# Attention and a 4-bit FFN on one core: projections joined to attention without a barrier, dequantisation respread

## Chip, core and metric

One core of a Trainium2 chip runs the whole layer as one program. The metric is the device time of that program in microseconds (us). Each matrix product of fp32 values is done in three TensorE passes on operands split into a high and a low part (high·high, low·high, high·low).

## What is computed

```python
def _L0_attn_ref(x, Wqkv, bqkv, Wo, bo):
    ...
    qkv = jnp.einsum('bsc,cf->bsf', x, Wqkv) + bqkv
    ...
    attn = jnp.einsum('bqd,bkd->bqk', q, k) * scale
    attn = jax.nn.softmax(attn, axis=-1)
    out = jnp.einsum('bqk,bkd->bqd', attn, v)
    return jnp.einsum('bqd,dc->bqc', out, Wo) + bo
...
    Wg = _dequant(gate_qweight, gate_scales, gate_qzeros, gate_g_idx)
    Wu = _dequant(up_qweight, up_scales, up_qzeros, up_g_idx)
    Wd = _dequant(down_qweight, down_scales, down_qzeros, down_g_idx)
    h = jax.nn.silu(xf @ Wg) * (xf @ Wu)
    out = h @ Wd
...
x = _layernorm(x + _L0_attn_ref(x, ...))
x = _layernorm(x + _L0_ffn_ref(x, ...))
```

There are 2048 tokens of 1024 values, one head of width 256, and an FFN of inner width 2752. `_dequant` takes a 4-bit value out of a word, subtracts a zero point and multiplies by a scale, group by group.

## The kernel before

**Projections** (`phase_qkv`). Tokens come in four chunks of 512. For each chunk PE makes q and k (128x512 matmuls, weights `a_w_hi`/`a_w_lo`) and then v (128x256 matmuls). ACT makes the high parts, DVE the low parts. The phase is a block of its own, and all engines meet at a barrier at its end (L290).

**Attention** (`Attention`). For each chunk c of queries PE makes four tiles of scores, t = 0 to 3, each four banks wide, into two halves of PSUM; so tile t = 2 waits until the exponentials of tile 0 are out. DVE takes the row maximum (L701), ACT the exponential (L636). Then 16 steps k follow: PE transposes probabilities (L764), ACT and DVE split them (`b_pt_hi` L651, `b_pt_lo` L682) and PE multiplies by v. DVE works in program order, and fillers stand between its `low` steps, at k = 5, 6, 9, 10, 13, 14. POOL adds the bias row `bo` to the residual tile x (`add_bo`, L600), computes 1/std (`rstd`), and forms sums of token tiles (`xe_sums`). SP loads Wo, bo and x right after the barrier. ACT and DVE split Wo, right after the exponentials and at k = 2 of chunk 0.

**Dequantisation** (`Dequant`). A unit is one 128-row piece of a weight matrix. POOL issues the load of its 4-bit words (`d_q`, L121) and an indirect gather of its scales and zero points (`d_sz`, L134). DVE does `mask` (L141), `centre` (L151, two inputs in SBUF) and `scale` (L158, the same). POOL stores the result to DRAM (L168, L172). `finish(u)` on POOL issues the load of unit u+2 once unit u is centred, waits until it is scaled, issues the gather of u+2 and stores u. 12 units are done beside the projections, then up to `UNITS_EARLY` = 29 beside attention as the fillers (`fill`), units 29 to 47 beside the first half of gate and up, the other 22 (of the down matrix) beside the second half.

**Gate and up** (`GateUp`). Two halves of 22 columns. A column loads a 1 MB block of weights, POOL forms four sums of its quadrants (L1010, L1014, L1018, L1027), ACT and DVE split each block (L991, L997), and PE does seven products of twelve matmuls in the order P5, P2, P7, P1, P6, P4, P3 (P1 and P6 of the next column come ahead of P4 and P3). DVE combines their results. In half 0 the 19 units stand in columns 1 to 10, two to a column (one in the first). A column's DVE masks both units at P1, and at P6 does the four operations centre, scale, centre, scale in a row. POOL's `finish` of these units stands between L1018 and L1027 two columns later. The `xe` work (loads, sums and stores of token tiles for the second half) follows in columns 12 to 16.

The down product ends the kernel. The order on each engine is written out by hand.

## Time and profile before

| | before |
|---|---|
| median of 3 runs | 1815.86 us (1812.75 to 1816.17) |
| the profiled execution | 1810.1 us, of which span 1808.3 us |
| PE busy | 1734.2 us, 96% |
| DVE, ACT, POOL busy | 60%, 32%, 32% |

The span runs from the first to the last instruction that the profiler saw. The share of one engine says how much of the span it worked; PE's idle time is 1808.3 − 1734.2 = 74.1 us in all, some of it at the very start and end. Beside idle time there is time in which PE runs at half its clock: the profile gives the granted clock of a stretch as a fraction.

### The profile page before, as it was taken

How to read it: one execution, taken by the hardware profiler on the slowest of the kernel's cores; microseconds unless marked ns; L12 is line 12 of the kernel's file. 1: busy time of each engine (PE TensorE's matmuls, PEld its weight loads, DVE VectorE, ACT ScalarE, POOL GpSimd, SP SyncE). 2: the span in 40 equal slices, each digit the busy share in tenths (PEclk: the TensorE clock that was granted, in tenths of full speed). 3: DMA queues.
4: the chain of work that ended last, by engine and by line, in shares of the span. 5: the costliest groups of instructions: out<-in, count | busy, mean ns of one | idle time of the engine just before them, and what ended most of it. 6: DMA issues, size and time to landing. Idle time of an engine off the chain costs nothing.

```text
span 1808.3 us, 21305 instructions
## 1 busy us (share of the span) xinstructions
PE 1734.2 (96%) x7944; PEld 1428.4 (79%) x7944; DVE 1084.0 (60%) x1472; ACT 577.5 (32%) x934; POOL 585.2 (32%) x597
## 2 busy tenths in 40 slices
PE   8996899978998999999999999999999999999997
PEld 7885778857887777878888888888888888888885
DVE  7564676755777776555667877777654324532332
ACT  4221342323522222223433333233242223323332
POOL 4233234662445655452234444454100000000111
PEclk9998999999999999999999999999999999999999
DMA  6655445584445555434424445344553336434344
GB/s 229 205 213 175 148 147 178 219 293 146 161 149 185 183 188 185 169 140 157 166 102 159 171 151 201 140 171 179 175 160 100 116 118 190 146 117 151 126 146 157
DMA packets 107398, 298.94 MB, mean 165 GB/s; under 512 B 13109, under 2 KB 13329, under 8 KB 100896
## 3 DMA queue, kind: packets, MB, share of 16 engines
q1 hardware_dynamic: 82944, 207.52, 32.7%
q0 software_dynamic: 23920, 86.91, 14.5%
q10 hardware_dynamic: 432, 3.15, 0.5%
q8 instruction: 64, 1.05, 0.2%
q14 instruction: 38, 0.31, 0.1%
HBM read 211.48 MB, written 86.32 MB: 165 GB/s over the span
## 4 chain that ended last, share of the span: by engine, by line
PE 70%; DMA 6%; DVE 5%; POOL 5%; issue 4%; ACT 1%; SPq 0%; DVEq 0%; ACTq 0%; POOLq 0%
PE ps L88 23%; PE ps L90 23%; PE ps L89 23%; DMA d_q<-q_gate 2%; DMA d_q<-q_up 2%; DVE d_val L151 1%; PE ps L1041 1%; PE ps L764 1%; DVE c_s L997 1%; DMA c_xe<-x_scratch 1%; DMA xe_scratch<-c_xe 1%; POOL w_in L168 1%; DMA x_scratch<-b_x 1%; POOL d_sz L134 1%; POOL b_x L600 1%
## 5 line engine op out<-in xcount | busy, mean ns | idle before, releaser
L1394 DVE TENSOR_TENSOR e_h<-e_h 128x512 fp32r<-128x512 f32 (+1 forms) x176 | 121.7, 691 | 274.8 <-ACT e_h L1389 274.7
L88 PE MATMUL ps<-c_T,c_s 128*128 128x512 f32 x680 | 268.2, 394 | 14.2 <-DVE c_s L997 14.2
L88 PE MATMUL ps<-e_w,e_h 128*128 128x512 f32 (+1 forms) x704 | 276.2, 392 | 0.0
L89 PE MATMUL ps<-e_w,e_h 128*128 128x512 f32 (+1 forms) x704 | 273.9, 389 | 0.0
L90 PE MATMUL ps<-e_w,e_h 128*128 128x512 f32 (+1 forms) x704 | 273.9, 389 | 0.0
L89 PE MATMUL ps<-c_T,c_s 128*128 128x512 f32 x680 | 266.6, 392 | 0.0
L90 PE MATMUL ps<-c_T,c_s 128*128 128x512 f32 x680 | 265.9, 391 | 0.0
L1389 ACT ACTIVATE e_h<-e_h 128x512 fp32r<-128x512 f32 (+1 forms) x176 | 111.1, 631 | 313.0 <-DMA e_h<-hs 307.0
L88 PE MATMUL ps<-c_B,c_s 128*128 128x512 f32 x528 | 207.4, 393 | 1.9 <-DVE c_s L997 1.9
L90 PE MATMUL ps<-c_B,c_s 128*128 128x512 f32 x528 | 206.4, 391 | 0.0
L89 PE MATMUL ps<-c_B,c_s 128*128 128x512 f32 x528 | 206.4, 391 | 0.0
L997 DVE TENSOR_TENSOR c_s<-c_sf,c_s 128x512 fp32r<-128x512 f32 x168 | 127.7, 760 | 95.3 <-ACT c_s L991 92.9
L991 ACT ACTIVATE c_s<-c_sf 128x512 fp32r<-128x512 f32 x168 | 105.9, 630 | 227.6 <-PE ps L90 199.6
L88 PEld LDWEIGHTS ps<-c_T,c_s 128*128 128x128 f32 x680 | 128.3, 189 | 45.2 <-DVE c_s L997 18.3
L472 POOL TENSOR_SCALAR e_var_eps<-e_mv 128x1 f32<-128x1 f32 x16 | 3.7, 228 | 492.8 <-DVE e_mv L1514 492.8
L88 PEld LDWEIGHTS ps<-e_w,e_h 128*128 128x128 f32 (+1 forms) x704 | 132.0, 187 | 34.4 <-issue 7.5
L997 DVE TENSOR_TENSOR c_s<-c_wf,c_s 128x512 fp32r<-128x512 f32 x130 | 121.8, 937 | 55.4 <-ACT c_s L991 53.9
L90 PEld LDWEIGHTS ps<-e_w,e_h 128*128 128x128 f32 (+1 forms) x704 | 132.0, 188 | 27.8
L89 PEld LDWEIGHTS ps<-e_w,e_h 128*128 128x128 f32 (+1 forms) x704 | 132.1, 188 | 26.9
L90 PEld LDWEIGHTS ps<-c_T,c_s 128*128 128x128 f32 x680 | 128.5, 189 | 27.2
L89 PEld LDWEIGHTS ps<-c_T,c_s 128*128 128x128 f32 x680 | 128.4, 189 | 26.4
L991 ACT ACTIVATE c_s<-c_wf 128x512 fp32r<-128x512 f32 x130 | 81.9, 630 | 161.8 <-PE ps L90 138.3
(157 smaller groups left out, 3061.0 us busy)
## 6 DMA issues: line engine op xcount, KB each, us to landing
c_wf<-w_in SPq DMA_DIRECT2D x42, 1024.0 KB, 7.0
e_h<-hs SPq DMA_DIRECT2D x168, 256.0 KB, 3.1
w_in<-d_val POOLq DMA_DIRECT2D x48, 448.0 KB, 8.1
hs<-c_h SPq DMA_DIRECT2D x84, 256.0 KB, 2.7
wd<-d_val POOLq DMA_DIRECT2D x22, 512.0 KB, 6.6
...
```

What stands on the lines that cost most here:

```text
L88: pe.matmul(out, lhs[0], rhs[0], start=first, stop=False, skip_group_check=chained)
L89: pe.matmul(out, lhs[0], rhs[1], start=False, stop=False, skip_group_check=chained)
L90: return pe.matmul(out, lhs[1], rhs[0], start=False, stop=last, skip_group_check=chained)
L134: pool.indirect_dma_start(out=out, out_offset=None, in_=self.d["table_" + name], in_offset=bass.IndirectOffsetOnAxis(ap=rows, axis=0)).the ...
L151: dve.tensor_tensor(out=self.val[u % 3][:, 0:width], in0=self.q[u % 2].bitcast(U8)[:, 0:width], in1=self.sz[u % 2].bitcast(U8)[:, at:at + ...
L168: eng.dma_start(self.d["w_in"][cut * 7:cut * 7 + 7, :, w, k, :].rearrange("j p n -> p j n"), val[:, 0:WIDE].rearrange("p (j n) -> p j n", ...
L600: pool.tensor_tensor(out=x[:, t, :], in0=x[:, t, :], in1=self.bo[:, :], op=ALU.add).then_inc(self.bo_added, 1)
L764: tr = pe.transpose(ps[:, self.pt_bank(k), t * P:(t + 1) * P], prob[:, t, k * P:(k + 1) * P], self.keep["ident"][:, :])
L991: act.activation(self.s_hl[b % 4][:, 0, :, :], src, ACT.Copy).then_inc(self.shi_done, 1)
L997: dve.tensor_tensor(self.s_hl[b % 4][:, 1, :, :], src, self.s_hl[b % 4][:, 0, :, :].bitcast(F32), ALU.subtract).then_inc(self.slo_done, 1)
L1389: act.activation(self.h[s][0:rows, 0, :], self.h[s].bitcast(F32)[0:rows, 1, :], ACT.Copy).then_inc(self.hhi_done, 1)
L1394: dve.tensor_tensor(self.h[s][0:rows, 1, :], self.h[s].bitcast(F32)[0:rows, 1, :], self.h[s].bitcast(F32)[0:rows, 0, :], ALU.subtract).the ...
```

## The change

1. `phase_qkv` becomes `projections`, a set of functions called ahead of attention's own in the same block: the barrier goes. The weights for q and k are loaded and split as 512 columns, and those for v as a separate 256 columns behind them.
2. Of the last chunk's value tiles, t = 2 and 3 are made behind the four score tiles of the first chunk of attention. PE waits for three exponentials first, then does these 48 matmuls of 128x256, and then the transposes. DVE does the first two value tiles ahead of units 10 and 11. SP's loads of Wo, bo and x now wait until the last value's low part is made. Wo is split at k = 8 (ACT) and k = 10 (DVE). On POOL `finish(12)` and `finish(13)` stand ahead of the first `add_bo`.
3. 32 units instead of 29 are early: fillers at k = 5, 6, 8, 9, 11, 12, 14, 15.
4. In half 0 of gate and up 16 units stand in 11 columns. The `xe` work stands one column later. In both halves the first unit of a column is masked at P2, centred at P7 and scaled at P1; a second one is masked at P1, centred at P6 and scaled at P3.

```diff
-UNITS_QKV, UNITS_EARLY = 12, 29
+UNITS_QKV, UNITS_EARLY = 12, 32
...
+    def sync(sp):
+        for k in range(KT):
+            sp.dma_start(x_f32[:, k, :], x_src[k][:, 0:CHUNK]).then_inc(x_in[k], 16)
+            sp.dma_start(w_f32[:, k, 0:2 * HEAD], w_src[k][:, 0:2 * HEAD]).then_inc(w_in[k], 16)
+        for k in range(KT):
+            sp.dma_start(w_f32[:, k, 2 * HEAD:3 * HEAD], w_src[k][:, 2 * HEAD:3 * HEAD]).then_inc(wv_in, 16)
...
+            last = c == CHUNKS - 1
+            if c and not last:
+                units(4 * (c - 1) + 2)
+            values(dve, c, range(TT // 2 if last else TT))
+            if last:
+                units(4 * (c - 1) + 2)
...
+    def late_vector(dve):
+        values(dve, CHUNKS - 1, range(TT // 2, TT))
...
+            if c < CHUNKS - 1:
+                value(pe, c, range(TT))
+            else:
+                value(pe, c, range(TT // 2))
+
+    def value_bank(c, t):
+        return 4 + t if c < CHUNKS - 1 or t < TT // 2 else t - 1
+
+    def value(pe, c, tiles):
+        for k in range(KT):
+            pe.wait_ge(wvlo_done, k + 1)
+            for t in tiles:
+                if k == 0 and c:
+                    pe.wait_ge(v_done, TT * (c - 1) + t + 1)
+                tok = slice(t * P, (t + 1) * P)
+                mm = three_pass(pe, ps[:, value_bank(c, t), 0:HEAD], (x_hi[:, k, tok], x_lo[:, k, tok]),
+                                (wv_hi[:, k, :], wv_lo[:, k, :]), k == 0, k == KT - 1)
+                if k == KT - 1:
+                    mm.then_inc(v_ready, 1)
+            if k < KT - 1:
+                mm.then_inc(x_used, 1)
+
+    def late_tensor(pe):
+
+        value(pe, CHUNKS - 1, range(TT // 2, TT))
...
+        sp.wait_ge(proj.q_out, 16 * CHUNKS)
+        sp.wait_ge(proj.vlo_done, NKEY)
         sp.dma_start(self.wo_f32[:, :, :], d["Wo"].rearrange("(h p) n -> p h n", p=P)).then_inc(self.wo_in, 16)
...
         u0 = UNITS_QKV
+        dq.finish(pool, u0, u0 + 2)
         pool.wait_ge(self.wo_in, 32)
         add_bo(0)
-        dq.finish(pool, u0, u0 + 7)
+        dq.finish(pool, u0 + 2, u0 + 8)
         rstd(0)
-        dq.finish(pool, u0 + 7, u0 + 10)
+        dq.finish(pool, u0 + 8, u0 + 12)
         add_bo(1)
-        dq.finish(pool, u0 + 10, u0 + 12)
+        dq.finish(pool, u0 + 12, u0 + 14)
         rstd(1)
-        dq.finish(pool, u0 + 12, u0 + 15)
+        dq.finish(pool, u0 + 14, u0 + 18)
         add_bo(2)
         for n in range(TT):
             self.xe_sums(pool, n, self.xe[n % 2])
-        dq.finish(pool, u0 + 15, UNITS_EARLY)
+            if n in (1, 2):
+                dq.finish(pool, u0 + 17 + n, u0 + 18 + n)
...
             if c == 0:
-                act.wait_ge(self.wo_in, 32)
-                for h in range(HT):
-                    act.activation(self.wo_hi[:, h, :], self.wo_f32[:, h, :], ACT.Copy).then_inc(self.wohi_done, 1)
+                proj.late_scalar(act)
...
+                if c == 0 and k == 8:
+                    act.wait_ge(self.wo_in, 32)
+                    for h in range(HT):
+                        act.activation(self.wo_hi[:, h, :], self.wo_f32[:, h, :], ACT.Copy).then_inc(self.wohi_done, 1)
...
-            if c:
+            if c == 0:
+                proj.late_vector(dve)
+            else:
                 for t in range(TT):
                     add(c - 1, t)
             for k in range(NKEY):
                 low(c, k)
-                if c == 0 and k == 2:
+                if c == 0 and k == 10:
                     for h in range(HT):
                         dve.wait_ge(self.wohi_done, h + 1)
                         dve.tensor_tensor(self.wo_lo[:, h, :], self.wo_f32[:, h, :], self.wo_hi[:, h, :].bitcast(F32),
                                           ALU.subtract).then_inc(self.wolo_done, 1)
                 elif c and 1 <= k < 1 + TT:
                     statistics(c - 1, k - 1)
-                elif c < CHUNKS - 1 and k in (5, 6, 9, 10, 13, 14):
+                elif c < CHUNKS - 1 and k in (5, 6, 8, 9, 11, 12, 14, 15):
...
+                if t == 0 and c == 0:
+                    pe.wait_ge(proj.qklo_done, 4 * CHUNKS)
+                if t == 1 and c == 0:
+                    pe.wait_ge(proj.v_done, NKEY - TT // 2)
...
-            if c:
+            if c == 0:
+                pe.wait_ge(self.exp_done, 3)
+                proj.late_tensor(pe)
...
+                if c == 0:
+                    pe.wait_ge(proj.vlo_done, k + 1)
...
-            more, columns = UNITS_IN - UNITS_EARLY, 10
+            more, columns = UNITS_IN - UNITS_EARLY, 11
...
+            if h == 0 and 14 <= j < 14 + TT:
+                attn.xe_store(sp, TT + j - 14, self.xe)
             if h == 0 and 13 <= j < 13 + TT:
-                attn.xe_store(sp, TT + j - 13, self.xe)
-            if h == 0 and 12 <= j < 12 + TT:
-                n = TT + j - 12
+                n = TT + j - 13
...
-            if h == 0 and 13 <= j < 13 + TT:
-                self.attn.xe_sums(pool, TT + j - 13, self.xe)
+            if h == 0 and 14 <= j < 14 + TT:
+                self.attn.xe_sums(pool, TT + j - 14, self.xe)
...
-            if name == "P1":
-                for u in self.units(h, jj % SLOTS - 1):
+            units = self.units(h, jj % SLOTS - (name in ("P1", "P6"))) if name else range(0)
+            for u in units[0:1]:
+                if name == "P2":
                     self.dq.mask(dve, u)
-            if name == "P6":
-                for u in self.units(h, jj % SLOTS - 1):
+                elif name == "P7":
                     self.dq.centre(dve, u)
+                elif name == "P1":
+                    self.dq.scale(dve, u)
+            for u in units[1:2]:
+                if name == "P1":
+                    self.dq.mask(dve, u)
+                elif name == "P6":
+                    self.dq.centre(dve, u)
+                elif name == "P3":
                     self.dq.scale(dve, u)
...
-        phase_qkv(nc, d, ps, keep, sem, dq)
         attn = Attention(nc, d, ps, keep, sem, dq)
+        proj = projections(nc, d, ps, keep, sem, dq)
```

Three places in the order of instructions follow. The first is PE at the end of the projections; `a_w` are weights, `a_x` tokens, `ps` is PSUM, `b_q_hl` the queries. Before:

```order
L88 MATMUL ps<-a_w_hi,a_x_hi 128x256
L89 MATMUL ps<-a_w_lo,a_x_hi 128x256
L90 MATMUL ps<-a_w_hi,a_x_lo 128x256
L290 UNCONDITIONAL_BRANCH
L1627 UNCONDITIONAL_BRANCH [waits barrier_Pool_Activation_PE_DVE_SP_release]
L88 MATMUL ps<-k_hi,b_q_hl 128x512 [waits b_q_in,const]
```

Now, at the same place (the value weights are called `a_wv`):

```order
L90 MATMUL ps<-a_wv_hi,a_x_hi 128x256
L91 MATMUL ps<-a_wv_lo,a_x_hi 128x256
L92 MATMUL ps<-a_wv_hi,a_x_lo 128x256
L90 MATMUL ps<-k_hi,b_q_hl 128x512 [waits a_qklo_done,b_q_in,const]
L91 MATMUL ps<-k_lo,b_q_hl 128x512
L92 MATMUL ps<-k_hi,b_q_hl 128x512
```

The branch and the wait for the barrier are gone; the first score matmul waits for q, k and its operands only. And behind the last score tile of chunk 0, now:

```order
L92 MATMUL ps<-k_hi,b_q_hl 128x512
L90 MATMUL ps<-a_wv_hi,a_x_hi 128x256 [waits a_v_done,a_wvlo_done,b_exp_done]
L91 MATMUL ps<-a_wv_lo,a_x_hi 128x256
L92 MATMUL ps<-a_wv_hi,a_x_lo 128x256
L90 MATMUL ps<-a_wv_hi,a_x_hi 128x256 [waits a_v_done]
```

There the value matmuls stand between the scores and the transposes, which came directly behind the scores before.

The second place is DVE in the k-loop of chunk 0 (`b_pt_lo` is the step `low`). Before:

```order
L682 TENSOR_TENSOR b_pt_lo<-ps,b_pt_hi 128x512 [waits b_pthi_done] x3
L715 TENSOR_TENSOR b_wo_lo<-b_wo_f_1705,b_wo_hi 128x1024 [waits b_wohi_done] x2
L682 TENSOR_TENSOR b_pt_lo<-ps,b_pt_hi 128x512 [waits b_pthi_done] x3
L141 TENSOR_SCALAR d_q_64<-d_q_64,shift 128x896 [waits d_q_in0]
L682 TENSOR_TENSOR b_pt_lo<-ps,b_pt_hi 128x512 [waits b_pthi_done]
L151 TENSOR_TENSOR d_val_61<-d_q_64,d_sz_62 128x896 [waits d_stored2,d_sz_in0,d_masked]
L158 TENSOR_TENSOR d_val_61<-d_val_61,d_sz_62 128x896 [waits d_centred]
```

Now:

```order
L454 TENSOR_TENSOR a_v_f_94<-ps,a_bias_v 128x256 [waits a_vlo_done,a_v_ready] x2
L457 TENSOR_TENSOR v_lo<-a_v_f_94,v_hi 128x256 [waits a_vhi_done] x2
L734 TENSOR_TENSOR b_pt_lo<-ps,b_pt_hi 128x512 [waits b_pthi_done] x6
L143 TENSOR_SCALAR d_q_64<-d_q_64,shift 128x896 [waits d_q_in0]
L734 TENSOR_TENSOR b_pt_lo<-ps,b_pt_hi 128x512 [waits b_pthi_done]
L153 TENSOR_TENSOR d_val_61<-d_q_64,d_sz_62 128x896 [waits d_stored2,d_sz_in0,d_masked]
L160 TENSOR_TENSOR d_val_61<-d_val_61,d_sz_62 128x896 [waits d_centred]
L734 TENSOR_TENSOR b_pt_lo<-ps,b_pt_hi 128x512 [waits b_pthi_done] x2
L143 TENSOR_SCALAR d_q_65<-d_q_65,shift 128x896 [waits d_q_in1]
```

The values' last steps stand ahead of the first `low`, the split of Wo has left the first steps, and the second unit's mask comes two `low` steps behind the first unit instead of three.

The third place is DVE in a gate/up column with two units (`c_s` is the low part of a weight block, `c_u` and `c_h` are combined products). Before:

```order
L141 TENSOR_SCALAR d_q_64<-d_q_64,shift 128x960 [waits d_q_in0]
L141 TENSOR_SCALAR d_q_65<-d_q_65,shift 128x960 [waits d_q_in1]
L1219 TENSOR_TENSOR c_u_1739<-c_p1s_1737,ps 128x512 [waits c_p1s_done,c_ready]
L997 TENSOR_TENSOR c_s_1719<-c_wf_1724,c_s_1719 128x512 [waits c_shi_done]
L151 TENSOR_TENSOR d_val_60<-d_q_64,d_sz_62 128x960 [waits d_stored1,d_rest_stored1,d_sz_in0,d_masked]
L158 TENSOR_TENSOR d_val_60<-d_val_60,d_sz_62 128x960 [waits d_centred]
L151 TENSOR_TENSOR d_val_61<-d_q_65,d_sz_63 128x960 [waits d_stored2,d_rest_stored2,d_sz_in1,d_masked]
L158 TENSOR_TENSOR d_val_61<-d_val_61,d_sz_63 128x960 [waits d_centred]
L1224 TENSOR_TENSOR c_h_1744<-c_p1s_1736,ps 128x512 [waits c_h_out00,c_ready]
L997 TENSOR_TENSOR c_s_1720<-c_sf_1727,c_s_1720 128x512 [waits c_shi_done]
```

Now:

```order
L153 TENSOR_TENSOR d_val_60<-d_q_65,d_sz_63 128x960 [waits d_stored1,d_rest_stored1,d_sz_in1,d_masked]
L1060 TENSOR_TENSOR c_s_111<-c_sf_117,c_s_111 128x512 [waits c_shi_done,c_ready]
L160 TENSOR_TENSOR d_val_60<-d_val_60,d_sz_63 128x960 [waits d_centred]
L143 TENSOR_SCALAR d_q_64<-d_q_64,shift 128x960 [waits d_q_in0]
L1282 TENSOR_TENSOR c_u_130<-c_p1s_128,ps 128x512 [waits c_p1s_done,c_ready]
L1060 TENSOR_TENSOR c_s_112<-c_wf_115,c_s_112 128x512 [waits c_shi_done]
L153 TENSOR_TENSOR d_val_61<-d_q_64,d_sz_62 128x960 [waits d_stored2,d_rest_stored2,d_sz_in0,d_masked]
L1287 TENSOR_TENSOR c_h_137<-c_p1s_129,ps 128x512 [waits c_h_out01,c_ready]
L1060 TENSOR_TENSOR c_s_113<-c_sf_119,c_s_113 128x512 [waits c_shi_done]
```

Between two `c_s` operations there is at most one centre or scale of a unit and one mask or scale beside it, where four stood in a row.

## Rows read from the trace of the kernel before

**Rows 1.** Waits of PE over the span: line, releaser, total us, times, longest

```profile
PE ps L88 <- DVE c_s L997: 16.1, 10, 2.7
PE ps L1041 <- DMA c_xs<-x_scratch: 15.9, 1, 15.9
PE ps L88 <- PEq L290: 13.6, 1, 13.6
...
PE ps L764 <- ACT b_prob L636: 4.7, 1, 4.7
```

**Rows 2.** Windows: length, busy time of engines, granted clock, DMA share, GB/s

```profile
150.00:160.00 10.00, 3.09 (x7) 2.48 (x8) 0.00 (x0) 0.00 (x0) 0.00 (x0) 0.50 0.45 144
540.00:560.00 20.00, 20.00 (x88) 16.22 (x88) 15.10 (x19) 5.92 (x10) 12.64 (x12) 1.00 0.57 203
560.00:700.00 140.00, 127.72 (x538) 102.03 (x537) 108.62 (x133) 38.76 (x66) 81.79 (x78) 0.98 0.53 182
580.00:600.00 20.00, 17.31 (x70) 13.71 (x69) 15.25 (x20) 4.70 (x9) 12.67 (x12) 0.91 0.56 202
640.00:660.00 20.00, 17.30 (x68) 13.48 (x67) 15.57 (x20) 4.65 (x8) 11.94 (x12) 0.91 0.46 156
```

**Rows 3.** Timeline of PE from 140 to 192: start, us, instruction, idle before

```profile
142.91 0.28 PE L89 MATMUL ps<-a_w_lo,a_x_hi 128*128 128x256 f32 x1
...
156.91 0.77 PE L88 MATMUL ps<-k_hi,b_q_hl 128*128 128x512 f32 x1 [13.60 <-PEq L290]
...
162.17 0.51 PE L88 MATMUL ps<-k_hi,b_q_hl 128*128 128x512 f32 x1
...
186.18 2.75 PE L764 MATMUL ps<-ident,b_prob 128*128 128x128 f32 x12 [4.66 <-ACT b_prob L636]
...
189.28 0.69 PE L88 MATMUL ps<-b_pt_hi,v_hi 128*128 128x512 f32 x1 [0.35 <-DVE b_pt_lo L682]
```

**Rows 4.** Timeline of DVE: start, join, first scores and k-loop of chunk 0

```profile
6.78 0.96 DVE L389 TENSOR_TENSOR a_w_lo<-a_w_f,a_w_hi 128x768 fp32r<-128x768 f32 x1 [0.49 <-ACT a_w_hi L357]
...
141.54 2.09 DVE L158 TENSOR_TENSOR d_val<-d_val,d_sz 128x896 f32<-128x896 f32 x2
...
165.23 2.29 DVE L701 TENSOR_REDUCE b_neg_max<-ps 128x1 f32<-128x2048 f32 x1 [18.94 <-PE ps L90]
...
173.11 3.18 DVE L151 TENSOR_TENSOR d_val<-d_q,d_sz 128x896 f32<-128x896 uint8 x1
...
183.99 1.09 DVE L151 TENSOR_TENSOR d_val<-d_q,d_sz 128x896 f32<-128x896 uint8 x1
...
190.34 2.35 DVE L715 TENSOR_TENSOR b_wo_lo<-b_wo_f,b_wo_hi 128x1024 fp32r<-128x1024 f32 x2
...
195.87 0.69 DVE L682 TENSOR_TENSOR b_pt_lo<-ps,b_pt_hi 128x512 fp32r<-128x512 f32 x1 [1.13 <-ACT b_pt_hi L651]
...
197.70 0.69 DVE L682 TENSOR_TENSOR b_pt_lo<-ps,b_pt_hi 128x512 fp32r<-128x512 f32 x1 [0.55 <-ACT b_pt_hi L651]
```

**Rows 5.** Timeline of ACT: a weight tile at the start, first exponential

```profile
5.91 0.84 ACT L357 ACTIVATE a_w_hi<-a_w_f 128x768 fp32r<-128x768 f32 x1 [0.34 <-DMA a_w_f<-Wqkv]
...
167.75 1.98 ACT L636 ACTIVATE b_prob<-ps,b_neg_bias 128x2048 f32<-128x2048 f32 x1 [22.34 <-DVE b_neg_bias L704]
```

**Rows 6.** Timeline of POOL and SP's queue, loads of chunk 0 and add_bo

```profile
156.73 0.38 SPq L559 DMA_DIRECT2D b_wo_f<-Wo  x1
...
165.51 9.84 POOL L600 TENSOR_TENSOR b_x<-b_x,b_bo 128x1024 f32<-128x1024 f32 x4 [17.11 <-DMA b_x<-x]
```

**Rows 7.** Chain of work from 580 to 625: start, us, what

```profile
584.80 0.22 POOL c_sf L1018
...
586.42 0.60 POOL d_q L121
...
590.06 7.76 DMA d_q<-q_gate
...
606.43 0.22 POOL c_sf L1018
```

More of the change, by code:

```diff
@@ L1 @@
+from collections import namedtuple
 import numpy as np
@@ new lines, in value_hi, with late_scalar, vector, units @@
+    def value_hi(act, c, t):
+        act.wait_ge(v_done, TT * c + t + 1)
+        act.activation(v_hi[:, c * TT + t, :], v_f32[:, t, :], ACT.Copy).then_inc(vhi_done, 1)
+    def late_scalar(act):
+        for t in range(TT // 2, TT):
+            value_hi(act, CHUNKS - 1, t)
+    def vector(dve):
+        for k in range(KT):
+            dve.wait_ge(xhi_done, k + 1)
+            dve.tensor_tensor(x_lo[:, k, :], x_f32[:, k, :], x_hi[:, k, :].bitcast(F32), ALU.subtract
+                              ).then_inc(xlo_done, 1)
+            dve.wait_ge(whi_done, k + 1)
+            dve.tensor_tensor(w_lo[:, k, :], w_f32[:, k, 0:2 * HEAD], w_hi[:, k, :].bitcast(F32), ALU.subtract
+                              ).then_inc(wlo_done, 1)
+        for k in range(KT):
+            dve.wait_ge(wvhi_done, k + 1)
+            dve.tensor_tensor(wv_lo[:, k, :], w_f32[:, k, 2 * HEAD:3 * HEAD], wv_hi[:, k, :].bitcast(F32), ALU.subtract
+                              ).then_inc(wvlo_done, 1)
+        dve.wait_ge(tab_in, 16 * 6)
+        dve.wait_ge(wvlo_done, KT)
+        step = Steps(dve, sem("a_step"), 0)
+        unpack_zeros(dve, step)
+        form_rows(dve, step)
+        dve.wait_ge(bias_in, 32)
+        dve.wait_ge(shift_in, 16)
+        def units(first):
+            for u in range(first, first + 2):
+                dq.mask(dve, u)
+            for u in range(first, first + 2):
+                dq.centre(dve, u)
+            for u in range(first, first + 2):
+                dq.scale(dve, u)
+        for c in range(CHUNKS):
+            if c:
+                units(4 * (c - 1))
+            for f in range(4):
+                dve.wait_ge(qkhi_done, 4 * c + f + 1)
+                if f < HT:
+                    hi, lo = q_hl[:, 0, f, :], q_hl[:, 1, f, :]
+                else:
+                    hi, lo = (t[:, f - HT, bass.ts(c, CHUNK)] for t in (k_hi, k_lo))
+                dve.scalar_tensor_tensor(out=lo, in0=ps[:, f, :], scalar=bias_col[:, f:f + 1], in1=hi.bitcast(F32),
+                                         op0=ALU.add, op1=ALU.subtract).then_inc(qklo_done, 1)
+            if c < CHUNKS - 1:
+                for k in range(KT):
+                    dve.wait_ge(xhi_done, KT * (c + 1) + k + 1)
+                    dve.tensor_tensor(x_lo[:, k, :], x_f32[:, k, :], x_hi[:, k, :].bitcast(F32), ALU.subtract
+                                      ).then_inc(xlo_done, 1)
+            last = c == CHUNKS - 1
[4 more added lines that the diff above has]
+                units(4 * (c - 1) + 2)
@@ new lines, in values @@
+    def values(dve, c, tiles):
+        for t in tiles:
+            dve.wait_ge(v_ready, TT * c + t + 1)
+            if c:
+                dve.wait_ge(vlo_done, TT * (c - 1) + t + 1)
+            dve.tensor_tensor(v_f32[:, t, :], ps[:, value_bank(c, t), 0:HEAD], bias_v[:, :], ALU.add).then_inc(v_done, 1)
+        for t in tiles:
+            dve.wait_ge(vhi_done, TT * c + t + 1)
+            dve.tensor_tensor(v_lo[:, c * TT + t, :], v_f32[:, t, :], v_hi[:, c * TT + t, :].bitcast(F32),
+                              ALU.subtract).then_inc(vlo_done, 1)
@@ new lines, in value_bank @@
+    def value_bank(c, t):
+        return 4 + t if c < CHUNKS - 1 or t < TT // 2 else t - 1
+    def value(pe, c, tiles):
+        for k in range(KT):
+            pe.wait_ge(wvlo_done, k + 1)
+            for t in tiles:
+                if k == 0 and c:
+                    pe.wait_ge(v_done, TT * (c - 1) + t + 1)
+                tok = slice(t * P, (t + 1) * P)
+                mm = three_pass(pe, ps[:, value_bank(c, t), 0:HEAD], (x_hi[:, k, tok], x_lo[:, k, tok]),
+                                (wv_hi[:, k, :], wv_lo[:, k, :]), k == 0, k == KT - 1)
+                if k == KT - 1:
+                    mm.then_inc(v_ready, 1)
+            if k < KT - 1:
+                mm.then_inc(x_used, 1)
@@ L706, in vector @@
                 fill()
-            if c:
+            if c == 0:
+                proj.late_vector(dve)
+            else:
                 for t in range(TT):
@@ L783, in tensor @@
                 mm.then_inc(self.scores_ready, 1)
-            if c:
+            if c == 0:
+                pe.wait_ge(self.exp_done, 3)
+                proj.late_tensor(pe)
+            else:
                 if c == 1:
@@ L1610, in _ @@
             def _(pool):
+                proj.gpsimd(pool)
                 attn.gpsimd(pool, gu)
```

276 lines of the change are left out of this document (107 added, 169 removed).

## The prediction

> **What bounds the kernel now.** The view to begin with is that of PE's waits [rows 1], since PE does nearly all of the span and little else can bound it. Four entries matter, and each lies in a place of its own: 13.6 us once, behind PE's own branch at L290, which is the barrier after the projections; 4.7 us once for the exponentials of chunk 0; 15.9 us once for token tiles that come back from DRAM ahead of gate and up; and 16.1 us in ten waits for DVE's low part of a weight block, up to 2.7 us each. The windows [rows 2] say where the last group lies: from 560 to 700 us PE is busy 127.72 of 140 us, so 12.3 us of the 16.1 are there. The window 540:560 is full with 88 matmuls, 0.227 us each. Windows also show what a wait costs beyond itself. In 580:600 and in 640:660 the granted clock is 0.91; a mean of 0.91 over 20 us loses 1.8 us, twice 3.6 us. At the barrier the clock of 150:160 is 0.50, the lower level of 1.2 GHz, after PE had stood for 13.6 us.
>
> **The join of projections and attention.** The timeline of PE [rows 3] shows the last value matmuls, a wait of 13.60 us, and the first score matmul at 156.91. The next eleven are at the low level: the thirteenth starts at 162.17, so twelve took 5.26 us where twelve at 0.227 take 2.72. The barrier therefore costs 13.6 + 2.5 us. Both go, because nothing that the first scores need is late: DVE's program order splits q and k ahead of units 10 and 11, whose last operations stand at 141.54 [rows 4], and the queries of chunk 0 were stored three chunks before.
>
> Without the late values PE would go on to wait for the exponentials, 4.66 us, and 0.35 us for the first low part of the probabilities [rows 3]. The 48 late matmuls, of 0.12 us (the last starts 143.31 − 0.28 = 143.03, the one before at 142.91), take 5.76 us of work that exists anyway and put it into this hole of 5.0 us. I take −5.0.
>
> A new wait is made too. The score tiles now start at 143.31 − 5.76 − 0.6 (the start, below) = 136.95; a tile is 24 matmuls or 5.45 us, so tile 0 is ready at 142.4 and PE wants the banks for tile 2 at 147.85. DVE still has units 10 and 11, whose last two operations end at 141.54 + 2.09 = 143.63, and two value operations have moved ahead of them: 128x256 each, where 128x1024 takes 2.35/2 = 1.18 us (Wo's low part [rows 4]), so 0.3 each. With a start 0.6 us earlier the row maximum comes near 143.9 and takes 2.29 us [rows 4], its small scaling 0.15 or so, and the exponential 1.98 [rows 5]: 148.4, or 148.7 with the hand-overs between engines. I take +0.9, with 0 and 2 as the ends. The sum here is −13.6 − 2.5 − 5.0 + 0.9 = −20.2.
>
> **The start.** The first w tile is 512 wide instead of 768. The high part took 0.84 us [rows 5] and the low part 0.96 [rows 4], one after the other ahead of the first matmul; a third of 1.80 is 0.6. The 256 columns for v come behind, when PE is busy with q and k. I take −0.6.
>
> **The k-loop of chunk 0.** This is where the change gives something back. Before, POOL's four `add_bo` operations ran at 165.51 to 175.35, 8.8 us after SP's load of Wo was issued at 156.73 [rows 6], beside the scores. Now SP waits for the last value's low part. PE does scores until 136.95 + 21.8 + 0.9 = 159.6, late values until 165.4, transposes (2.75 us [rows 3]) until 168.1, and the first product with v starts near 168.2. The last value's low part is there at about 167; 8.8 us on, `add_bo` runs at 176 to 186. Before, `low(5)` stood at 195.87 and the first product at 189.28 [rows 3, 4], 6.6 us apart, and steps are 1.83 us apart [rows 4]. So now `low(5)` stands at 174.8, and `add_bo` lies across the steps k = 6 to 11, in which DVE does centre and scale of unit 14, all of unit 15, and Wo's low part.
>
> Row 173.11 shows what that means: a centre took 3.18 us while POOL ran `add_bo`, and 1.09 us at 183.99, when POOL was idle [rows 4]. It cost 2.1 us, nearly one of POOL's four operations (9.84/4 = 2.46 us). In the old place that hit nothing, for DVE waited for scores anyway. In the k-loop DVE's slack against PE is about 1.9 us (`low(5)` ends at 196.56, the sixth product at 189.28 + 5 × 1.83 = 198.43). A step with centre and scale asks for 0.69 + 2 × 1.09 = 2.87 us in 1.83 and uses 1.0 of it even undisturbed. Unit 14 with two operations stretched by 2.1 each: 1.0 + 4.2 − 1.9 = 3.4 us of stall. Unit 15 meets what is left of the four operations, one or so: 2.2. Wo's low part, 2.35 us at k = 10 [rows 4], now has no slack before it: 0.69 + 2.35 − 1.83 = 1.2. Unit 16's load is queued on POOL behind `add_bo`: 0.2. The sum is +7.0. Its ends are 0 (DVE's operations fall into gaps, as the slack of a ring of four would let them) and 9.8 (each of four operations of POOL holds DVE up once, 4 × 2.46). Row 173.11 is the nearest, so I stay near the upper end.
>
> [...]
>
> **The other chunks.** Eight fillers instead of six stand in a k-loop, three steps to a unit: 3 × 0.69, a mask (taken as one more `low`) and 2 × 1.09 = 4.94 us in 5.49. It fits, and the cover is the same slack of 1.9 us; if that is gone each unit costs 1.0 or less. The 15.9 us wait [rows 1] ends a chain that starts at the last `rstd` on POOL; the three additional stores and the second `add_bo` shift both ends about alike. I take 0, with ±2.
>
> **Gate and up.** The chain [rows 7] shows the loop. POOL's sum (L1018) runs at 584.80, the load of the first of two units is issued at 586.42, of the second at 590.06, and lands 7.76 us on, at 597.8; then DVE masks, does centre, scale, centre, scale, then the next `c_s`, and POOL's sum comes again at 606.43. That is 21.6 us a column, where PE needs 84 × 0.227 = 19.1. DVE sets this, and its 4 operations in a row are what PE's `c_s` stands behind. Now one or two such operations stand between two `c_s`. A second unit is masked at P1, five products (5 × 2.72 = 13.6 us) behind the `c_s` that releases L1018, and its words land 5.3 + 7.8 = 13.0 us behind it: 0.6 to spare. A first unit has three products, 8.2 us, and its words land 1.6 + 7.8 = 9.4 behind, or 1.2 us late; DVE has time for that: it is busy 108.62 of the 140 us [rows 2] even with two units to each column. Both waits leave the chain, and so does the clock: −12.3 − 3.6 = −15.9. One column in two has one unit only, so the ends are −8 (half the waits remain) and −16.
>
> **Sum.** −20.2 − 0.6 + 7.0 + 0 − 15.9 = −29.7 us. On the profiled execution's 1810.1 that is 1780.4. The median of the runs shown is 1815.86, 5.8 above it; the same shift gives 1786 us.
>
> **Rivals.**
> *No stall in the k-loop:* add_bo falls into gaps, 1779 us. For it speaks that the slack of a ring of four tiles is regained in steps without fillers; against it, row 173.11.
> *Gate/up keeps half or all of its waits,* because a first unit's words come 1.2 us late and the mask stops DVE ahead of a `c_s`: 1794 to 1802 us. For it: the margin of 0.6 us; against: 7.76 us is the longest landing on that chain.
> *The hole at the join is not closed:* the late values' add and split stand ahead of `low(0)` on DVE and ahead of the first high part on ACT, and the exponentials come later behind units 10 and 11; the 5.0 and up to 9 us more come back: 1800 us.
> *Slower:* the queue on POOL. `finish(14)` stands behind `add_bo(0)`, which stands behind SP's loads, and these behind the last value. Unit 16's mask on DVE then holds every `low` behind it, and PE with it. By the sum `add_bo` ends at 186 and the mask is reached at about 190. It decides only when the loads end more than 33 us later than worked out, as 512 KB tiles would if the 16 DMA engines were full of other work; the result is then 1820 us or more.
>
> **Chances.** The likeliest as summed, 1780 to 1792 us: 55%. No stall in the k-loop, 1779: 20%. Gate/up keeps its waits: 17%. Hole not closed: 5%, of which 1% reaches back to within 0.2% of the time before. Slower: 3%. A measurement of this kernel tells about 0.2% (3.6 us) from no change. So faster 96%, same 1%, slower 3%. The range 1773 to 1801 takes in the first three cases but the worst of the third, and the bounds of the k-loop term (−7, +3) and of the gate/up term (+8).
>
> **What the profile after would show.** Right: no wait of PE behind a branch, full clock from about 137 us on; PE goes from scores to value matmuls to transposes with less than 1 us idle. A POOL row of `add_bo` of 9 to 11 us at about 176, with centre and scale of 2 to 3 us in it, and waits of PE for `b_pt_lo` of 3 to 10 us in that loop. In 560:700 no idle of PE, no clock below 1.00, and `c_s` waits only where the `xe` work stands. Wrong: `add_bo` at another time; single units' masks in gate/up with idle time released by `d_q`; a new wait of PE at the third score tile over 2 us; a token wait far from 15.9 us.

## The result and the profile after

The changed kernel takes 1790.32 us (median of 4 runs, 1789.94 to 1794.28) against 1816.01 us (4 runs, 1812.75 to 1820.59): a ratio of 0.9862, 95% interval 0.9836 to 0.9887. The forecast was 1786, range 1773 to 1801. The profiled executions are 1790.45 and 1810.1 us, spans 1788.6 and 1808.3: the one of before lay 5.9 us under its median, the one of after on it. So the traces have 19.7 us to explain where the medians show 25.7.

PE's waits over the span, after (the view of [rows 1]):

```profile
PE ps L90 <- DVE b_pt_lo L734: 15.6, 13, 3.4
PE ps L1104 <- DMA c_xs<-x_scratch: 14.9, 1, 14.9
...
PE ps L90 <- DVE c_s L1060: 3.7, 2, 2.8
PE ps L90 <- ACT b_prob L686: 3.3, 3, 2.4
```

and one line of the same view before, which [rows 1] does not show:

```profile
PE ps L88 <- DVE b_pt_lo L682: 3.3, 7, 0.7
```

The barrier and most waits for `c_s` are gone; the token wait is nearly what it was. The waits for low parts of the probabilities rose from 3.3 us to 15.6, and the 4.7 us for the exponentials of chunk 0 gave way to three waits of 3.3 us in all, the longest 2.44 us at 353.60. Windows of the same trace (length, busy time, granted clock, DMA share, GB/s), to be laid beside [rows 2]:

```profile
180.00:200.00 20.00, 13.71 (x66) 10.86 (x65) 18.03 (x15) 5.32 (x9) 17.01 (x12) 0.91 0.42 149
...
353.00:374.43 21.43, 19.66 (x85) 15.77 (x85) 14.73 (x14) 6.18 (x9) 15.09 (x12) 0.92 0.56 197
560.00:700.00 140.00, 140.00 (x616) 115.21 (x615) 114.72 (x136) 43.31 (x74) 77.48 (x69) 1.00 0.53 174
```

From 560 to 700 us gate and up is full, at the full clock, with 616 matmuls where 538 were. But two stretches of attention now have idle time and a lower clock. Where each microsecond went is read from the timeline of PE, at places that both programs have (start of a matmul, us):

| | before | after | gain so far |
|---|---|---|---|
| first product with v, chunk 0 | 189.28 | 167.51 | 21.8 |
| the same, chunk 1 | 253.02 | 239.54 | 13.5 |
| chunk 2 | 316.61 | 305.09 | 11.5 |
| chunk 3 | 380.18 | 374.43 | 5.8 |
| end of the token wait | 411.31 | 408.89 | 2.4 |
| token transposes behind the last `c_B` wait | 457.02 | 455.55 | 1.5 |
| end of the span | 1808.3 | 1788.6 | 19.7 |

Attention gives back nearly all that the join won; what is left at the end is the gain of gate and up. PE's waits in question, after:

```profile
189.44 0.77 PE L90 MATMUL ps<-b_pt_hi,v_hi 128*128 128x512 f32 x1 [3.43 <-DVE b_pt_lo L734]
193.88 0.47 PE L90 MATMUL ps<-b_pt_hi,v_hi 128*128 128x512 f32 x1 [0.84 <-DVE b_pt_lo L734]
199.78 0.47 PE L90 MATMUL ps<-b_pt_hi,v_hi 128*128 128x512 f32 x1 [2.02 <-DVE b_pt_lo L734]
...
353.60 0.79 PE L90 MATMUL ps<-k_hi,b_q_hl 128*128 128x512 f32 x1 [2.44 <-ACT b_prob L686]
```

The rows of DVE, after:

```profile
176.33 1.08 DVE L153 TENSOR_TENSOR d_val<-d_q,d_sz 128x896 f32<-128x896 uint8 x1
...
179.98 2.35 DVE L143 TENSOR_SCALAR d_q<-d_q,shift 128x896 uint8<-128x896 uint8 x1
...
182.86 2.69 DVE L153 TENSOR_TENSOR d_val<-d_q,d_sz 128x896 f32<-128x896 uint8 x1
185.58 3.12 DVE L160 TENSOR_TENSOR d_val<-d_val,d_sz 128x896 f32<-128x896 f32 x1
...
189.22 3.91 DVE L769 TENSOR_TENSOR b_wo_lo<-b_wo_f,b_wo_hi 128x1024 fp32r<-128x1024 f32 x2
...
196.82 1.09 DVE L153 TENSOR_TENSOR d_val<-d_q,d_sz 128x896 f32<-128x896 uint8 x1 [1.90 <-issue]
...
261.71 1.09 DVE L153 TENSOR_TENSOR d_val<-d_q,d_sz 128x896 f32<-128x896 uint8 x1 [2.28 <-DMA d_sz<-table_gate,idx_in]
...
276.93 4.22 DVE L143 TENSOR_SCALAR d_q<-d_q,shift 128x896 uint8<-128x896 uint8 x1
...
342.79 6.28 DVE L143 TENSOR_SCALAR d_q<-d_q,shift 128x896 uint8<-128x896 uint8 x1
```

and of POOL:

```profile
179.44 11.46 POOL L648 TENSOR_TENSOR b_x<-b_x,b_bo 128x1024 f32<-128x1024 f32 x4 [11.44 <-DMA b_x<-x]
271.19 9.46 POOL L648 TENSOR_TENSOR b_x<-b_x,b_bo 128x1024 f32<-128x1024 f32 x4
339.09 9.48 POOL L648 TENSOR_TENSOR b_x<-b_x,b_bo 128x1024 f32<-128x1024 f32 x4
```

In chunk 0 the mask, centre and scale of unit 15 lie inside `add_bo` and take 2.35, 2.69 and 3.12 us, where a mask alone takes 0.68 and row 183.99 of [rows 4] had 1.09; unit 14 went ahead of it undisturbed (1.08 us at 176.33). In chunks 1 and 2 a centre waits for its gather (2.28 us; 2.59 in chunk 2), and a mask takes 4.22 and 6.28 us: it starts inside an `add_bo` and ends 0.5 us behind that one's end (271.19 + 9.46 = 280.65; 276.93 + 4.22 = 281.15). The next row maximum stands behind the mask on DVE, the exponential behind that, and PE waits for it (2.44 us at 353.60).

### The profile page after: what moved, and what is told of

Its sections match the earlier page's. It is cut to its first block, busy times and chain, and to the rows that moved or that the text cites. A ratio compares the mean times of both kernels' runs of the same rounds, so it can differ in the third digit from the quotient of the medians.

```text
span 1788.6 us, 21336 instructions
## 1 busy us (share of the span) xinstructions
PE 1731.2 (97%) x7944; PEld 1428.2 (80%) x7944; DVE 1094.1 (61%) x1480; ACT 578.8 (32%) x942; POOL 586.0 (33%) x597
## 3 DMA queue, kind: packets, MB, share of 16 engines
q8 instruction: 64, 1.05, 0.2%
## 4 chain that ended last, share of the span: by engine, by line
PE 80%; DMA 7%; DVE 5%; POOL 4%; issue 2%; ACT 1%; SPq 0%; ACTq 0%; POOLq 0%; DVEq 0%
PE ps L90 27%; PE ps L91 26%; PE ps L92 26%; DMA d_sz<-table_up,idx_in 1%; PE ps L1104 1%; DMA c_xe<-x_scratch 1%; POOL b_x L648 1%; DVE b_stats L509 1%; DMA d_sz<-table_gate,idx_in 1%; DMA xe_scratch<-b_xe 1%; DMA xe_scratch<-c_xe 1%; DMA b_x<-x 1%; DVE b_neg_max L753 1%; DVE d_val L153 1%; DVE b_pt_lo L734 1%
## 5 line engine op out<-in xcount | busy, mean ns | idle before, releaser
L1060 DVE TENSOR_TENSOR c_s<-c_wf,c_s 128x512 fp32r<-128x512 f32 x130 | 115.5, 888 | 76.7 <-ACT c_s L1054 75.3
```

The costliest lines, as they stand in the source:

```text
L1060: dve.tensor_tensor(self.s_hl[b % 4][:, 1, :, :], src, self.s_hl[b % 4][:, 0, :, :].bitcast(F32), ALU.subtract).then_inc(self.slo_done, 1)
```

## Experiments

"The changed kernel" below is the one of this study; its profile is the one above. In the table, places are those of the table above. The runs were made in four series, in which the kernel before had medians of 1816.01 (changed), 1813.73 (e1, e2, e4, e5), 1815.99 (e3, e6, e7, e8) and 1816.29 us (e9, e10, e11); each ratio is to the kernel before in its own series. Differences of medians between series, as given below, carry these 2 to 3 us as an uncertainty.

| kernel | median us (range, runs) | ratio to before | chunk 0 | chunk 1 | chunk 2 | chunk 3 | tokens |
|---|---|---|---|---|---|---|---|
| changed | 1790.32 (1789.94 to 1794.28, 4) | 0.9862 [0.9836, 0.9887] | 167.51 | 239.54 | 305.09 | 374.43 | 408.89 |
| e1 | 1802.38 (1799.08 to 1806.55, 6) | 0.9939 [0.9923, 0.9955] | 189.39 | 253.10 | 316.66 | 380.22 | 412.55 |
| e2 | 1781.96 (1781.38 to 1784.13, 5) | 0.9823 [0.9808, 0.9838] | 167.82 | 232.82 | 298.22 | 367.53 | 401.62 |
| e3 | 1789.39 (1788.47 to 1791.25, 4) | 0.9854 [0.9835, 0.9874] | 172.75 | 238.61 | 304.05 | 373.33 | 407.43 |
| e4 | 1776.46 (1775.80 to 1776.71, 5) | 0.9790 [0.9776, 0.9805] | 167.36 | 237.38 | 300.98 | 364.53 | 393.86 |
| e5 | 1781.33 (1779.23 to 1787.23, 5) | 0.9822 [0.9803, 0.9841] | 168.55 | 241.11 | 306.85 | 378.03 | 401.69 |
| e6 | 1772.11 (1769.20 to 1773.52, 5) | 0.9758 [0.9740, 0.9776] | 170.38 | 234.00 | 297.56 | 361.16 | 391.78 |
| e7 | 1756.07 (1755.60 to 1759.77, 5) | 0.9675 [0.9658, 0.9692] | 167.61 | 231.17 | 294.73 | 358.28 | 378.06 |
| e8 | 1787.40 (1785.38 to 1790.26, 5) | 0.9847 [0.9829, 0.9865] | 166.66 | 238.96 | 303.63 | 370.71 | 403.20 |
| e9 | 1777.01 (1776.15 to 1780.72, 5) | 0.9784 [0.9770, 0.9797] | 169.45 | 241.62 | 308.12 | 377.39 | 398.70 |
| e10 | 1752.91 (1751.82 to 1755.42, 5) | 0.9653 [0.9640, 0.9667] | 166.77 | 230.36 | 293.91 | 358.44 | no wait |
| e11 | 1762.18 (1760.34 to 1766.58, 5) | 0.9710 [0.9692, 0.9727] | 172.17 | 236.88 | 300.46 | 365.13 | 380.86 |

**e1: the spread in gate and up alone, on the kernel before.** The only edit is that of the last `if name` in the change's diff.

> The kernel before, with one part of the change alone: in gate and up the dequantisation's mask, centre and scale stand one to a product instead of four in a row; still 19 units in ten columns, still the barrier. Theory (the row of four operations on DVE is what PE's waits for the low part of a weight block stand behind): PE's waits between 560 and 700 us, 12.3 us before, fall under 2 us, the clock there is 1.00, and the kernel is 13 to 16 us faster than before. Rival (the load of a unit's words, not the row of four, sets the loop, and with two units in each column the words of the first unit come too late for its earlier mask): waits of 5 us or more remain and the gain is 8 us or less.

PE's waits for `c_s` between 555 and 700 us, and the window beside [rows 2]:

```profile
PE ps L88 <- DVE c_s L997: 3.3, 6, 1.1
```

```profile
560.00:700.00 140.00, 136.67 (x593) 110.48 (x593) 116.72 (x138) 42.24 (x72) 91.12 (x81) 1.00 0.58 194
```

12.3 us of waits became 3.3, a little above the 2 expected, and the clock is whole. The gain is 0.6%, 11 us (medians 1813.73 and 1802.38), short of the 13 to 16 expected and above the 8 of the rival. The row of four is the cause of most. What is left is perhaps the rival in small: with two units to a column DVE still waits for words (2.28 us at 615.03). In eleven columns it does not cost PE any more: e4 has 19 units there and no wait.

**e2: POOL's first `add_bo` behind the steps of chunk 0.**

```diff
-        dq.finish(pool, u0, u0 + 2)
+        dq.finish(pool, u0, u0 + 6)
         pool.wait_ge(self.wo_in, 32)
         add_bo(0)
-        dq.finish(pool, u0 + 2, u0 + 8)
+        dq.finish(pool, u0 + 6, u0 + 8)
```

> The changed kernel, with POOL's first addition of the bias row to x moved from among the steps of chunk 0 to behind them (behind the store of unit 17). Theory (in chunk 0 that addition and DVE's operations with two inputs in SBUF exclude each other): the waits for the low parts of the probabilities in chunk 0, 3.4 + 0.8 + 2.0 us in the changed kernel, fall to under 2 us in sum and the centre and scale of unit 15 from 2.7 and 3.1 us to 1.1 each; chunk 1 begins 5 to 8 us earlier. Against that a mask among the scores of chunk 1 meets the addition and is held up by 3 to 6 us, which costs PE 0 to 4 us. Net 2 to 7 us faster than the changed kernel. Rival (three steps to a unit and the split of Wo are simply too much for DVE in this loop): the waits stay above 4 us.

```profile
188.50 0.47 PE L90 MATMUL ps<-b_pt_hi,v_hi 128*128 128x512 f32 x1 [0.35 <-DVE b_pt_lo L734]
...
204.72 4.15 DVE L143 TENSOR_SCALAR d_q<-d_q,shift 128x896 uint8<-128x896 uint8 x1
```

Chunk 1 begins 6.7 us earlier than in the changed kernel; the waits of 3.43, 0.84 and 2.02 us in the steps of chunk 0 are one of 0.35. A mask among the scores of chunk 1 now takes 4.15 us, and PE loses 0.31 us by it. The median is 8.4 us lower (7 by the ratios), at the upper end of the 2 to 7 expected; the rival is out. So eight fillers and Wo's split fit into this loop; the addition beside them did not.

**e3: the late values ahead of the scores again.** `value(pe, c, range(TT))` in every chunk, the three late functions empty, value banks 4 to 7.

> The changed kernel with all value tiles of the last chunk made ahead of the scores again (the barrier stays away). Theory (the late values fill the hole in which PE waits for the exponentials of chunk 0): the hole of about 5 us opens again, the first product with v starts 3 to 5 us later than in the changed kernel, and the time rises by as much, if nothing behind swallows it. Rival (the hole is filled by nothing, PE only waits elsewhere): the first product with v starts within 1 us of the changed kernel's 167.5.

The hole opens, as the timeline of PE shows:

```profile
170.16 2.79 PE L814 MATMUL ps<-ident,b_prob 128*128 128x128 f32 x12 [4.75 <-ACT b_prob L682]
172.75 0.77 PE L90 MATMUL ps<-b_pt_hi,v_hi 128*128 128x512 f32 x1
```

and chunk 0's products start 5.2 us later, yet chunk 1 begins 0.9 us *earlier* and the time is the same. With the values done early, SP's loads start early too:

```profile
173.81 9.43 POOL L644 TENSOR_TENSOR b_x<-b_x,b_bo 128x1024 f32<-128x1024 f32 x4
```

`add_bo` ends at 183.2 and meets only the mask of unit 14 (2.50 us at 181.24); its centre and scale take 1.08 and 1.09 us, and PE's waits in the loop shrink to one of 0.16 us. The expectation had left room for this (if nothing behind swallows it). This run also gives the share of the barrier, with the earlier start of PE, apart from the late values: its first product starts 16.5 us earlier than before (189.28 − 172.75). In the change, the late values fill one hole and dig another.

**e4: 29 early units, the old filler steps.** `UNITS_EARLY = 29`, POOL's `finish` ranges cut to match, Wo's split at k = 11 (10 is a filler step here):

```diff
-                elif c < CHUNKS - 1 and k in (5, 6, 8, 9, 11, 12, 14, 15):
+                elif c < CHUNKS - 1 and k in (5, 6, 9, 10, 13, 14):
```

> The changed kernel with 29 units beside attention instead of 32 and the old filler steps (5, 6, 9, 10, 13, 14; the split of Wo at 11), so that gate and up have 19 units in eleven columns. Theory (the gathers of scales come too late at three steps to a unit: DVE waited 2.3 and 2.6 us for them in chunks 1 and 2, and PE 1.0 and 1.3 us behind): these waits vanish, the waits at the scores that come from a mask held up by the addition of the bias row do not, gate and up stays free of waits; 2 to 6 us faster than the changed kernel before gate and up, 0 to 2 us lost in it. Rival (the denser fillers cost nothing of their own): within 1 us of the changed kernel before gate and up.

13.9 us faster than the changed kernel (13 by the ratios), far more than the 2 to 6 expected ahead of gate and up. Chunks 1 and 2 take 63.60 and 63.55 us, as before (63.59 and 63.57), instead of 65.55 and 69.34. DVE waits for no gather, and the masks that meet `add_bo` take 2.30 us: the addition stands earlier in the chunk and is nearly over when the mask comes (265.77 + 9.50 = 275.27, the mask from 273.46 to 275.76). In chunk 3 the wait of 2.87 us for a low part (ACT's normalising, behind POOL's `rstd`) is gone too. The expectation missed the last two: I thought that the masks would stay. Gate and up, with 19 units in eleven columns, has no wait in 560:700. From the token transposes to the end e4 takes 1334.9 us, the changed kernel 1333.1, e6 (29 units too) 1332.6 and e1 1338.1, where the kernel before took 1351.3: the spread gives most, eleven columns instead of ten the rest, and the three additional early units nothing that stands out of the noise.

**e5: sums of tokens ahead of the third `add_bo`.**

```diff
-        add_bo(2)
         for n in range(TT):
             self.xe_sums(pool, n, self.xe[n % 2])
+            if n == 1:
+                add_bo(2)
```

> The changed kernel, with POOL's sums of the first two token tiles ahead of its third addition of the bias row instead of behind it (9.5 us of POOL's time out of the chain of sums, stores and loads that ends in the token wait of 14.9 us). Theory (that chain, not the work of PE ahead of it, decides when gate and up can begin): the sums start about 9 us earlier, the last standard deviations of chunk 2 come 3 to 6 us earlier, PE's wait of 2.9 us in chunk 3 vanishes and the token wait ends 4 to 7 us earlier; 4 to 7 us faster. Rival (the transfers behind the sums are as slow as before or collide with the stores of units, or the wait is set by the loads of weights): the token wait ends within 1.5 us of 408.9.

The sums start 7.9 us earlier (340.59 for 348.50) and the token wait ends 7.2 us earlier (8.79 us long instead of 14.86), though chunk 3 starts 3.6 us later, since the addition now meets fillers and PE waits 3.81 us for the residuals. The wait of 2.87 us in chunk 3 is gone, as expected, and the median is 9.0 us lower (7 by the ratios) where 4 to 7 were expected. But the way is not the one expected. The chain of work shows the last store of chunk 2's results and the load behind it, in the changed kernel and in this one:

```profile
390.30 9.40 DMA x_scratch<-b_x
400.17 8.68 DMA c_xs<-x_scratch
```

```profile
389.22 3.76 DMA x_scratch<-b_x
393.45 8.20 DMA c_xs<-x_scratch
```

The store starts only 1.1 us earlier; 5.6 us come from its landing in 3.76 us instead of 9.40; why it lands sooner no run shows. Here the chain showed what e7 takes up: a load of tokens that stands right behind that store.

**e8: a pause between the additions.**

```diff
+                if t:
+                    pool.wait_ge(self.bo_added, TT * c + t)
```

> The changed kernel, with POOL waiting for each of the four additions of the bias row before it issues the next. Theory (a mask on DVE that meets a run of additions issued back to back doesn't get in between them but stands until the run ends, 4.2 and 6.3 us in chunks 1 and 2): with a pause between the additions the masks take at most 3 us, PE's wait of 2.4 us for an exponential in chunk 2 goes, 2 to 5 us faster than the changed kernel. Rival (the mask waits for something else than the run): masks of 4 and 6 us remain, the time is within 1 us.

The timeline of DVE:

```profile
276.14 2.27 DVE L143 TENSOR_SCALAR d_q<-d_q,shift 128x896 uint8<-128x896 uint8 x1
...
341.11 1.59 DVE L143 TENSOR_SCALAR d_q<-d_q,shift 128x896 uint8<-128x896 uint8 x1
```

The masks take 2.27 and 1.59 us where they took 4.22 and 6.28, while `add_bo` itself got longer (10.23 us for 9.46). Both end well inside the run (2.3 and 4.8 us ahead of its end), so in these two chunks it is the additions back to back that hold the mask. PE's 2.44 us for the exponential is 0.16 (a wait for the residuals rose from 0.50 to 2.12), and the token wait ends 5.7 us earlier; the medians are 2.9 us apart with touching ranges, so the size stays unclear.

**e6: e4 and e2 together.**

> The changed kernel with 29 early units and the old filler steps, and with the first addition of the bias row behind the steps of chunk 0 (both of the earlier experiments together). Theory (the two stalls lie in different chunks and add up): chunk 0 loses at most 1 us to waits for low parts instead of 4.1, chunks 1 and 2 stay at 63.6 us each, and the time is 4 to 7 us below the kernel with 29 units alone. Rival (what is won ahead of the token wait is lost in it): the token wait grows by as much and the time is within 1.5 us of that kernel.

4.4 us under e4, at the lower end of the 4 to 7 expected. In the chunks the two add up: chunk 0 takes 63.62 us instead of the 70.02 of e4, and chunks 1 and 2 63.56 and 63.60. In the time they do not quite: 4.4 us is about half of what e2 gave by itself (8.4). In the execution traced, the wait at the third score tile was 2.16 us instead of 0.44, and the token wait 1.3 us longer than in e4.

**e7 and e9: the first token blocks ahead in SP's queue,** on e6 and on the changed kernel. SP's queue in the changed kernel:

```profile
385.53 5.10 SPq L633 DMA_DIRECT2D x_scratch<-b_x  x4
396.04 4.00 SPq L614 DMA_DIRECT2D b_x<-x  x4
400.17 0.64 SPq L1030 DMA_DIRECT2D c_xs<-x_scratch  x1
```

The first token block holds tokens of chunk 0, stored long before, but its load is written behind the loads of x, which wait for the stores of chunk 2.

```diff
                 for j in range(2):
                     gu.load_weights(sp, j)
+                self.dq.all_stored(sp, UNITS_EARLY)
+                for s in range(2):
+                    sp.wait_ge(self.xe_out[s], 32 * (TT // 2))
+                for n in range(3):
+                    gu.load_tokens(sp, n)
             if c == CHUNKS - 1:
-                self.dq.all_stored(sp, UNITS_EARLY)
-                for n in range(6):
+                for n in range(3, 6):
                     gu.load_tokens(sp, n)
```

> The kernel with 29 early units and the addition behind chunk 0, and in SP's queue the loads of the first three token blocks of gate and up ahead of the stores of chunk 2's results and the loads of x behind them (they stood behind loads that wait for those stores; a wait on the stores of the token sums is added). Theory (the token wait of 14 to 16 us is an order in SP's queue: the first block holds tokens of chunk 0, stored long before, and its load is queued behind chunk 2's stores): the wait ends 8 us or more earlier, and the time falls by 7 to 12 us more. Rival (16 busy DMA engines set it): the wait falls by under 3 us.

> The changed kernel as it is (32 units early, first addition of the bias row among the steps of chunk 0) with the order of SP's queue alone altered: the loads of the first three token blocks ahead of the stores of chunk 2's results. Theory (the token wait is that order, whatever lies ahead of it): the wait of 14.9 us falls to 3 to 7 us and the time by 8 to 12 us; the stalls of chunks 0 to 2 stay as in the changed kernel. Rival (with 32 units the stores of the last units, finished among the sums, keep the tokens back): the wait falls by under 4 us.

PE's timeline in e7:

```profile
378.06 1.11 PE L1108 MATMUL ps<-ident,c_xs 128*128 128x128 f32 x4 [4.90 <-DMA c_xs<-x_scratch]
```

and in e9:

```profile
398.70 1.12 PE L1108 MATMUL ps<-ident,c_xs 128*128 128x128 f32 x4 [3.94 <-DMA c_xs<-x_scratch]
```

On e6 the wait falls from 15.75 to 4.90 us and the time by 16.0; on the changed kernel from 14.86 to 3.94 and by 13.3, while chunks 0 to 2 keep their stalls. Expected were 7 to 12 and 8 to 12 us; in the executions traced the gains are 12.7 and 9.7 us (1772.45 to 1759.77; 1790.45 to 1780.72), close to the 10.9 us that either wait lost; for e7 and e9 these are the slowest of their runs. The wait was for the most part an order in a queue.

**e10: the first token block ahead of the weights as well,** on e7: `load_tokens(sp, 0)` stands ahead of the two `load_weights`.

> The fastest kernel so far with the load of the first token block also ahead of the loads of the first two weight blocks in SP's queue. Theory (what is left of the token wait, 4.9 us, is 2 MB of weights ahead of 1 MB of tokens): the wait falls by 3 us or more and the time by 1 to 4 us. Rival (the weight blocks are needed as early, and PE then waits for them): within 1 us.

No token wait is left, and no wait for weights came instead; 3.2 us faster, inside the 1 to 4 expected. At 1752.91 us, ratio 0.9653, it is the fastest of all and beats both kernels.

**e11: values first, on e7.**

> The fastest kernel so far (29 units, addition of the bias row behind chunk 0, tokens ahead in the queue) with all value tiles of the last chunk made ahead of the scores. Theory (the late values are worth the hole of 4 to 5 us at the join, and in the changed kernel this was given back only because they push the loads of x, and with them the addition, into the steps of chunk 0): now that the addition lies elsewhere, values first cost 3 to 6 us. Rival (the late values are worth nothing in any surroundings): within 1.5 us of the fastest kernel.

6.1 us slower than e7 by the medians, with ranges apart, where 3 to 6 were expected. With `add_bo` out of the loop the late values are worth their hole, and by the medians a little more. Where the 6.1 us lie isn't settled: in the executions traced the products of chunk 0 start 4.6 us later than in e7 and those of chunk 3 6.9, but the token wait then is 0.85 us instead of 4.90, and only 2.4 us are left at the end of the span (1760.4 and 1758.0).

## Why the prediction was right, and where it was wrong

The range and the sign held; of the terms, two held in size, one was small, and one failed.

*The join and the start,* −20.2 and −0.6: measured −21.8 at the first product with v. PE's first matmul starts 1.0 us earlier (6.80 for 7.79) rather than 0.6. The wait at the third score tile, forecast at 0.9 with ends of 0 and 2, is 0.44 us (148.22 on PE's timeline); the same place shows 2.16 us in e6 and 1.97 in e9. One more wait, 1.05 us, was not forecast: `low(0)` behind the last values, at 167.51. That the late values are worth 5.0 is right for the hole alone (5.2 in e3). That they cost as much a few steps on (e3) I had worked out in the next term, without seeing that the two are one trade.

*The k-loop of chunk 0,* +7.0: measured 72.03 − 63.74 = +8.3, of which 6.3 are the three waits shown above. That the addition beside the loop is the cause is shown by e2, which takes 6.7 us of it back. The sum came out near, but not from its own parts, and that is partly luck. `add_bo` stood at 179.4 rather than 176, since its loads took 12.8 us (SP issued Wo at 166.61) instead of 8.8. So unit 14, to which the sum gave 3.4 us, went free; unit 15 was held in all three operations, its mask too; and the queue on POOL, put at 0.2, cost the third wait, 2.02 us: the gather of unit 16 was issued behind the addition, at 191.77, and its centre could start at 196.82 only. The Trainium skill, page "SBUF — State Buffer", section "Who interferes with whom", says that a VectorE instruction with two inputs in SBUF contends with a GpSimd instruction that reads SBUF. The 2.69, 3.12 and 3.91 us (Wo's split) in this loop agree.

*Gate and up,* −15.9: −18.2 measured from 455.55 to the end. The mechanism is right (no wait, clock 1.00; e1 shows it alone); the term was mis-sized, since I took the clock from a mean over two windows. Counting matmuls gives it: (616 − 538) × 0.227 = 17.7.

*The other chunks,* "I take 0, with ±2": this step failed. It cost 12.0 us, from the start of chunk 1's products to the token transposes (216.0 us against 204.0): 2.0 in chunk 1, 5.8 in chunk 2, 4.3 from there. "It fits, and the cover is the same slack" counted DVE's work only. The gather for unit u + 2 is issued when unit u is scaled, and the one that the centre at 261.71 waits for landed 9.5 us behind its issue, as the chain of work shows:

```profile
252.14 9.49 DMA d_sz<-table_gate,idx_in
```

That is too late at three steps to a unit. And a mask "taken as one more `low`", 0.69 us, took 4.22 and 6.28 beside POOL's additions. That they "shift both ends about alike" was wrong: the second and third `add_bo` moved 3.3 and 5.6 us on, counted from the first product of their chunks, and the masks only 1.0 and 1.6; and the sums' chain moved on behind the additions. In the kernel before, a mask had met the last part of each addition:

```profile
281.42 9.47 POOL L600 TENSOR_TENSOR b_x<-b_x,b_bo 128x1024 f32<-128x1024 f32 x4
289.45 1.93 DVE L141 TENSOR_SCALAR d_q<-d_q,shift 128x896 uint8<-128x896 uint8 x1
...
345.03 9.49 POOL L600 TENSOR_TENSOR b_x<-b_x,b_bo 128x1024 f32<-128x1024 f32 x4
352.69 2.32 DVE L141 TENSOR_SCALAR d_q<-d_q,shift 128x896 uint8<-128x896 uint8 x1
```

These rows, 1.93 and 2.32 us where a mask alone takes 0.68, stood in the trace that the prediction was made from, and would have shown what a later addition costs. e4 takes all of the 12.0 us back. What of its 13.9 us is gathers and what the moved additions isn't told apart fully; e8 shows the second to be about 5 us at the token wait.

I had the token wait as the end of a chain of POOL's work and transfers. e7 and e9 show that SP's order puts that chain ahead of a load that doesn't need it. The order did not keep what was won ahead of the wait from arriving, for its chain runs behind PE's own work on chunk 2 and moves with it: e4 comes to the wait 14.6 us earlier than the changed kernel and leaves it 15.0 us earlier. What ate the join's gain are the stalls in chunks 0 to 3.

As the sum: −21.8 + 8.3 + 12.0 − 18.2 = −19.7 us, against −29.7 forecast. Of the 10 us missed the median shows 4, since the profiled execution before lay 5.9 us under its median and the one after on its own; the prediction had carried that shift over to the changed kernel too. That is luck: 1816.0 − 19.7 gives 1796, still inside the range but outside the case called likeliest, 1780 to 1792, in which the measured 1790 lies.
